# Expert mixture on TensorE tiles: up products in two row tiles of 64, down products and gate in column tiles of 64 and 48, experts in pairs

## The chip, the core and the metric

The kernel runs on one core of a Trainium2 chip. The metric is the device time of the whole program in microseconds; the time before is the median of three runs. A profile is one further execution, with its own time. Engines are named as the profile names them: PE is TensorE's matmuls and PEld its weight loads, DVE is VectorE, ACT is ScalarE, POOL is GpSimd, SP is the queue that issues the transfers of this stage.

## What is computed

The program is a tower of five stages on 8 images of 3136 tokens with 64 channels, all in float32: window attention, time mixing, an expert choice, a two-layer recurrence, and last a mixture of eight experts. Only the last stage is changed. Cut to that stage, the reference is:

```
h = h + recurrence(layernorm(h))                    # the stage before
xf = layernorm(h)                                   # N tokens x 64
probs = softmax(xf @ gate_w + gate_b)               # 8 experts
top2_vals, top2_idx = top_k(probs, 2)
cw = zeros(N, 8) with top2_vals at top2_idx
out = 0
for e in range(8):
    y = gelu(xf @ W1[e] + b1[e]) @ W2[e] + b2[e]    # 64 -> 128 -> 64
    out = out + cw[:, e] * y
h = h + out
```

Every token goes through all eight experts; the gates are zero for six of them.

## The kernel before

`expert_pairs` handles the tokens in 28 blocks. A block is 112 token positions (`TB`) of all 8 images, so a tile of tokens is 112 partitions by 512 columns (`BC`), 64 for each image. After the layer norm PE transposes the block in four pieces (`turn`, L1218), two images at a time, so that `xT` has the 64 channels of an even image on partitions 0 to 63 and those of an odd image on partitions 64 to 127, with 448 columns (`HALF_TOK`, four images of 112 tokens).

For an expert e there are two up products (`up`, L1236), one for the even images and one for the odd ones. Both run over all 128 partitions of `xT`; the weights `w1[0]` and `w1[1]` hold zeros in the half that isn't wanted. Each gives 128 hidden units by 448 columns in a PSUM bank of its own (`p_h[side]`). ACT applies GELU to each and writes `hT` (L1295). The down products (`down`, L1244) turn that round: for each of the 8 images the 128 by 112 piece of `hT` is the stationary operand and the 64 columns of `w2` move, which gives 112 tokens by 64 channels. DVE multiplies the 112 by 512 result with the gates into `weighted` (`weigh`, L1374), and POOL adds it up in `acc` (`accumulate`, L1403). The gate product (`gate`, L1229) has a 112-token piece of `xT` as stationary operand. The bias of the down products comes as one more product of the turned gates with `b2` (`bias`, L1270), which DVE adds to the hidden state (L1381); the sum of that and `acc` (L1385) is stored.

Every float32 matmul of the program stands in the trace as two weight loads and two matmuls (two passes), so an up product is two PE rows and the down products of an expert are sixteen.

The order on each engine is written out by hand: `pipeline(engine, [(lag, stage), ...], n)` runs, in step t, every listed stage for block t minus lag, in the order of the list. What is "block i" for a stage of lag 2 is therefore "block i + 1" for one of lag 1 in the same step. For 24 of the 31 steps it is a hardware loop with two steps to a turn. The lists before are:

```
PE:   (2, turn_gates), (2, first_experts), (1, gate), (2, other_experts), (2, bias), (0, turn)
ACT:  (2, copy_gates), (2, gelu 0..2), (1, exp), (2, gelu 3..7), (0, copy_turned)
```

`first_experts` is up 0, up 1, down 0; `other_experts` alternates up e and down e - 1. There are two banks for the up products, two `hT`, two banks for the down products (`p_y`) and two `weighted`, all used alternately by expert; the bias product has a bank of its own, `p_bias`. The gates of a block are made by DVE in two stages: `choose` (thirteen small operations on 112 by 64, each waiting for the one before) finds the two best experts, ACT takes the exponential in between (`exp`, with a table load before it and one after it), and `make_gates` scales them. `turn_gates` on PE (L1263) and `copy_gates` on ACT turn them for the bias product.

## Time and profile before

| | |
|---|---|
| median of three runs | 5032.09 us (5030.96 to 5034.8) |
| the profiled execution | 5034.42 us, span 5032.6 us |
| share of time busy in the span: PE, PEld, DVE, ACT, POOL | 94%, 79%, 36%, 39%, 16% |
| the changed stage: first transfer of its input to the end of the span | 4225.75 us to 5032.6 us |

The span is the profiled program from its first to its last instruction. Busy shares of the span mix five stages. In a row of the trace, "128*112 128x64" is a matmul over 128 rows with 112 stationary columns and 64 moving ones; a matmul's duration runs from its start to its modelled end, and the next one can start long before that. In a merged row of the timeline the time is from the first start to the last end.

### The profile page before, as it was taken

The numbers are of one execution on the slowest core, as the hardware profiler recorded it, in microseconds if no ns is written. First come the engines' busy times: TensorE is split into PE (matmuls) and PEld (weight loads), VectorE is DVE, ScalarE is ACT, GpSimd is POOL, SyncE is SP. The second block draws the span as 40 slices with busy tenths as digits, with TensorE's granted clock in tenths as the row PEclk, the third lists the DMA queues.
The fourth block names the chain that finished last, engine by engine and source line by source line (L and its number), as shares of the span: only waits on it lengthen the run. The fifth ranks groups of instructions, "written<-read, shape, count | busy, mean of one in ns | idle before, by whom it ended". The sixth has DMA issues, their size and how long they took to land. (4 is left out here: it accounts for less than half of the span.)

```text
span 5032.6 us, 586133 instructions
## 1 busy us (share of the span) xinstructions
PE 4736.6 (94%) x271220; PEld 3953.7 (79%) x271220; DVE 1809.5 (36%) x4639; ACT 1948.7 (39%) x7566; POOL 787.1 (16%) x624
## 2 busy tenths in 40 slices
PE   8979998999997999999999999999999997999999
PEld 6766665444444999999999999999999996777777
DVE  5755555888885111111111111111111112455554
ACT  3421111223322444444444444444444443444454
POOL 1113332222221000000000000000000001444444
PEclk9989998999997999999999999999999998999999
DMA  1110000000000000000000000000000000000000
GB/s 41 41 31 1 0 0 10 8 9 9 9 7 19 5 5 5 5 5 5 5 5 5 5 5 5 5 5 5 5 5 5 5 5 24 19 15 18 15 18 11
DMA packets 112170, 50.86 MB, mean 10 GB/s; under 512 B 99901, under 2 KB 100862, under 8 KB 112110
## 3 DMA queue, kind: packets, MB, share of 16 engines
q1 hardware_dynamic: 110222, 48.17, 4.3%
q10 hardware_dynamic: 1888, 1.87, 0.1%
q8 instruction: 41, 0.67, 0.1%
q14 instruction: 19, 0.16, 0.0%
HBM read 30.68 MB, written 19.27 MB: 10 GB/s over the span
## 5 line engine op out<-in xcount | busy, mean ns | idle before, releaser
L1022 PE MATMUL bank<-rn_h,rn_w_hh 128*32 128x8 f32 x200960 | 2408.5, 179 | 85.8 <-ACT rn_h L1147 78.2
L1022 PEld LDWEIGHTS bank<-rn_h,rn_w_hh 128*32 128x32 f32 x200960 | 2130.7, 111 | 120.8 <-ACT rn_h L1147 113.3
L1147 ACT ACTIVATE rn_h<-bank 128x16 f32<-128x16 f32 x6280 | 1151.8, 183 | 1470.8 <-PE bank L1022 1231.5
L1022 PE MATMUL bank<-rn_h,rn_w_up 128*32 128x32 f32 x25120 | 597.9, 201 | 0.0
L1135 DVE COPY rn_late<-rn_h 128x64 f32<-128x64 f32 x784 | 145.4, 185 | 1094.8 <-ACT rn_h L1147 1094.8
L1118 DVE TENSOR_TENSOR rn_fc<-bank,rn_fc_bias 64x64 f32<-64x64 f32 x393 | 85.1, 216 | 1206.6 <-PE bank L1050 1206.6
L1244 PEld LDWEIGHTS bank<-ep_m_w,ep_m_hT 128*112 128x112 f32 x3584 | 383.8, 179 | 75.7 <-issue 66.8
L1022 PEld LDWEIGHTS bank<-rn_h,rn_w_up 128*32 128x32 f32 x25120 | 434.2, 110 | 4.2
L783 PE MATMUL bank<-ec_w_down,ec_hT 128*112 128x512 f32 x896 | 405.1, 600 | 29.2 <-DVE ec_weighted L904 29.2
L164 POOL MEMSET n_minus_half<- 112x8 f32 x4 | 0.4, 104 | 2674.3 <-POOLq L946 2631.4
L1295 ACT ACTIVATE ep_m_hT<-bank,ep_m_b 128x448 f32<-128x448 f32 x448 | 280.7, 633 | 287.1 <-PE bank L1236 265.2
L1244 PE MATMUL bank<-ep_m_w,ep_m_hT 128*112 128x64 f32 x3584 | 376.7, 260 | 0.0
L783 PEld LDWEIGHTS bank<-ec_w_down,ec_hT 128*112 128x112 f32 x896 | 154.8, 178 | 251.7 <-issue 194.8
L1374 DVE TENSOR_TENSOR ep_m_weighted<-bank,ep_m_gates 112x512 f32<-112x512 f32 x224 | 154.9, 691 | 336.0 <-PE bank L1244 224.5
L1022 PE MATMUL bank<-rn_rnn_x,rn_w_x 128*32 128x32 f32 x12592 | 261.6, 201 | 0.0
L139 POOL TENSOR_TENSOR n_squares<-n_centred 112x512 f32<-112x512 f32 x112 | 116.4, 1039 | 845.0 <-DVE n_centred L132 845.0
L1403 POOL TENSOR_TENSOR ep_acc<-ep_acc,ep_m_weighted 112x512 f32<-112x512 f32 x168 | 220.6, 1313 | 141.4 <-DVE ep_m_weighted L1374 141.4
L897 DVE TENSOR_REDUCE ec_chosen<-ec_weighted 112x64 f32<-112x512 f32 x224 | 226.8, 1023 | 0.0
L1236 PE MATMUL bank<-ep_xT,ep_m_w_even 128*128 128x448 f32 x448 | 220.6, 574 | 0.7 <-ACT ep_m_hT L1295 0.6
L1236 PE MATMUL bank<-ep_xT,ep_m_w_odd 128*128 128x448 f32 x448 | 206.6, 543 | 0.0
L170 POOL TENSOR_TENSOR n_rstd<-n_rstd,n_minus_half 112x8 f32<-112x8 f32 x112 | 184.0, 1643 | 17.4 <-DVE n_rstd L148 9.0
L1022 PEld LDWEIGHTS bank<-rn_rnn_x,rn_w_x 128*32 128x32 f32 x12592 | 178.4, 111 | 0.1
(186 smaller groups left out, 4693.2 us busy)
## 6 DMA issues: line engine op xcount, KB each, us to landing
rn_rnn_x<-normed_turned SPq DMA_DIRECT2D x787, 8.0 KB, 1.9
wa_x<-in_x SPq DMA_DIRECT2D x28, 448.0 KB, 4.5
normed_turned<-ec_xT_rnn SPq DMA_DIRECT2D x28, 224.0 KB, 2.7
rnn_out<-rn_fc SPq DMA_DIRECT2D x392, 16.0 KB
ep_rnn<-rnn_out SPq DMA_DIRECT2D x28, 224.0 KB, 2.7
out<-ep_result SPq DMA_DIRECT2D x28, 224.0 KB, 2.3
ec_w_down<-in_ffn_w_down SPq DMA_DIRECT2D x1, 512.0 KB, 3.9
rn_w_hh<-in_rnn_w_hh SPq DMA_DIRECT2D x2, 256.0 KB, 2.9
```

Source lines behind the costliest of these rows:

```text
L139: pool.tensor_tensor(self.squares[:, par], self.centred[:, par], self.centred[:, par], ALU.mult)\
L170: pool.tensor_tensor(self.rstd[:, par], self.rstd[:, par], self.minus_half[:], ALU.pow)\
L783: mm = pe.matmul(p_e[b % 2][0:TB, :], tokens_of(par, m, b), w_down[:, m], start=(m == 0), stop=(m == KH - 1))
L897: dve.tensor_reduce(chosen[:, b * C:(b + 1) * C], weighted[b % 2][:].rearrange("p e c -> p c e"), X, ALU.add).then_inc(chosen_ready, 1)
L1022: return pe.matmul(dst.rearrange("p t b -> p (t b)"), weights, moving, start=start, stop=False, skip_group_check=True, tile_position=(0, Q ...
L1135: dve.tensor_copy(late[:, :, part], h[1][:, :, part]).then_inc(copied, 1)
L1147: act.activation(h[layer][:, :, s % STEP_LOOP], sums[layer][s // GROUP % 2][:, :, s % GROUP], ACT.Tanh)\
L1236: pe.matmul(p_h[side][:, 0:HALF_TOK], w1[side][:, e], xT[par][:], start=True, stop=True)\
L1244: mm = pe.matmul(p_y[e % 2][0:TB, b * C:(b + 1) * C], hT[e % 2][:, b % 2, b // 2 * TB:(b // 2 + 1) * TB], w2[:, e * C:(e + 1) * C], start= ...
L1295: act.activation(hT[e % 2][:, side], p_h[side][:, 0:HALF_TOK], ACT.Gelu, bias=b1[:, e:e + 1])\
L1374: dve.tensor_tensor(by_batch(weighted[e % 2][:]), by_batch(p_y[e % 2][0:TB, :]), gates[par][:, e::EXPERTS].unsqueeze(2).broadcast_to([TB, ...
L1403: pool.tensor_tensor(acc[par][:], acc[par][:] if e > 1 else weighted[0][:], weighted[e % 2][:], ALU.add).then_inc(acc_ready, 1)
```

## The change

Six things are changed, all in `expert_pairs` and its inputs.

- **Up products.** The zero-padded weights are gone. One `w1` holds the 64 rows of weights twice, on partitions 0 to 63 and again on 64 to 127. The even images' product uses only the upper 64 rows of the array (row tile 0), the odd images' product only the lower 64 (row tile 64). An expert's pair of products waits once, not once a side, and writes two of now four banks. One `sem_inc` stands ahead of each pair.
- **Down products and gate.** The 112 tokens of a piece are split into 64 and 48, in column tiles at 0 and 64: two matmuls of 64 and 48 stationary columns in place of one of 112. The gate's moving operand has 16 columns in place of 128.
- **Order.** Experts go two by two: up 2 and 3, down 0 and 1, up 4 and 5, and so on. Up 0 and 1 of a block are made one step earlier, ahead of down 6 and 7 of the block before. On DVE the `weigh` stages go two by two as well, `choose` is cut into two halves, and `make_gates` goes behind the last `weigh`. The turn goes from the end of a step to the start of the next, which is the same place.
- **Buffers.** Four `hT` and four `weighted` in place of two. The gate product moves into free columns of bank 0, beside the turned block.
- **Bias.** `p_bias` is gone: the bias product goes into the bank of the down products that `weigh` of expert 6 has freed, and so waits for it, and `down` of expert 1 of the next block waits for the bias to be read.
- **ACT.** GELU of experts 2 to 5 ahead of `exp`, 6 and 7 and then 0 and 1 of the next block behind it.

```diff
-        p_x, p_gate, p_gT, p_bias = bank[0:4]
-        p_h, p_y = bank[4:6], bank[6:8]
+        p_x, p_gate, p_gT = bank[0], bank[0][0:TB, HALF_TOK:HALF_TOK + B * EXPERTS], bank[1]
+        p_h, p_y = bank[2:6], bank[6:8]
+        HALVES = ((0, C), (C, TB))
...
                 for p in range(PAIRS):
-                    mm = pe.matmul(p_gate[0:TB, 2 * p * EXPERTS:2 * p * EXPERTS + PW], xT[par][:, p * TB:(p + 1) * TB],
-                                   w_gate[:], start=True, stop=True)
+                    for lo, hi in HALVES:
+                        mm = pe.matmul(p_gate[lo:hi, 2 * p * EXPERTS:2 * (p + 1) * EXPERTS],
+                                       xT[par][:, p * TB + lo:p * TB + hi], w_gate[:], start=True, stop=True,
+                                       tile_position=(0, lo))
...
             def up(i, par, e):
+
+                wait_count(pe, h_ready, i, 2 * EXPERTS, 2 * e - 2)
+                pe.sem_inc(begun, 1)
                 for side in range(2):
-                    wait_count(pe, h_ready, i, 2 * EXPERTS, 2 * e + side - 1)
-                    pe.matmul(p_h[side][:, 0:HALF_TOK], w1[side][:, e], xT[par][:], start=True, stop=True)\
-                      .then_inc(h_mm, 1)
+                    rows = slice(side * C, side * C + C)
+                    mm = pe.matmul(p_h[e % 2 * 2 + side][:, 0:HALF_TOK], w1[rows, e], xT[par][rows],
+                                   start=True, stop=True, tile_position=(side * C, 0))
+                mm.then_inc(h_mm, 1)
...
                 for b in range(B):
-                    mm = pe.matmul(p_y[e % 2][0:TB, b * C:(b + 1) * C],
-                                   hT[e % 2][:, b % 2, b // 2 * TB:(b // 2 + 1) * TB], w2[:, e * C:(e + 1) * C],
-                                   start=True, stop=True)
+                    for lo, hi in HALVES:
+                        at = b // 2 * TB
+                        mm = pe.matmul(p_y[(par + e) % 2][lo:hi, b * C:(b + 1) * C],
+                                       hT[e % 4][:, b % 2, at + lo:at + hi], w2[:, e * C:(e + 1) * C],
+                                       start=True, stop=True, tile_position=(0, lo))
...
                 pe.wait_ge(gates_copied, i + 1)
-                wait_former(pe, partial, i, ago=1)
-                pe.matmul(p_bias[0:TB, :], gatesT[par][:], b2[:], start=True, stop=True).then_inc(bias_mm, 1)
-
-            pipeline(pe, [(2, turn_gates), (2, first_experts), (1, gate), (2, other_experts), (2, bias), (0, turn)], NBLK)
+                pe.wait_ge(weighted_ready, i * EXPERTS + (EXPERTS - 1))
+                pe.matmul(p_y[par][0:TB, :], gatesT[par][:], b2[:], start=True, stop=True).then_inc(bias_mm, 1)
...
+            pipeline(pe, [(1, turn), (2, turn_gates), (2, two(up, 2)), (1, gate), (2, two(down, 0)), (2, two(up, 4)),
+                          (2, two(down, 2)), (2, two(up, 6)), (2, two(down, 4)), (1, two(up, 0)), (2, two(down, 6)),
+                          (2, bias)], NBLK)
...
+            pipeline(act, [(1, copy_turned), (2, copy_gates), (2, gelu_some(2, 6)), (1, exp), (2, gelu_some(6, EXPERTS)),
+                           (1, gelu_some(0, 2))], NBLK)
...
-            pipeline(dve, [(3, finish), (2, weigh_some(0, 1)), (1, choose), (2, weigh_some(1, 3)), (0, add_rnn),
-                           (0, norm.bind_centre(dve)), (2, weigh_some(3, 4)), (0, norm.bind_sum(dve)),
-                           (1, make_gates), (2, weigh_some(4, EXPERTS))], NBLK)
+            pipeline(dve, [(2, weigh_some(0, 2)), (3, finish), (1, choose), (2, weigh_some(2, 4)), (0, add_rnn),
+                           (0, norm.bind_centre(dve)), (2, weigh_some(4, 6)), (0, norm.bind_sum(dve)),
+                           (1, choose_second), (2, weigh_some(6, EXPERTS)), (1, make_gates), (2, add_bias)], NBLK)
...
+            pipeline(pool, [(2, add_some(1, 4)), (0, norm.bind_square(pool)), (2, add_some(4, 6)),
+                            (0, norm.bind_scale(pool, turned)), (2, add_some(6, EXPERTS))], NBLK)
```

On PE the start of a step in the loop read like this before (each row is an instruction of the program, with its output's size; a float32 matmul is one row here; REGISTER_ALU and ISA rows set up a wait):

```order
L1263 MATMUL bank<-identity,ep_m_gates 64x112
L76 ISA
L1236 MATMUL bank<-ep_xT,ep_m_w_even 128x448
L1236 MATMUL bank<-ep_xT,ep_m_w_odd 128x448
L76 REGISTER_ALU
L1236 MATMUL bank<-ep_xT,ep_m_w_even 128x448
L76 REGISTER_ALU
L1236 MATMUL bank<-ep_xT,ep_m_w_odd 128x448
L1241 ISA
L76 ISA
L1244 MATMUL bank<-ep_m_w,ep_m_hT 112x64 x8
L1229 MATMUL bank<-ep_m_w_gate,ep_xT 112x128 x4
```

In the changed kernel the same place reads as follows; the last two rows stand there four times in turn, and behind them come the down products of expert 0 and 1, each as eight rows of 64x64 and eight of 48x64 in turn.

```order
L1221 MATMUL bank<-identity,n_xn 128x112 x4
L76 REGISTER_ALU
L1265 MATMUL bank<-identity,ep_m_gates 64x112
L76 ISA
L1243 MATMUL bank<-ep_xT,ep_m_w 128x448 x2
L76 REGISTER_ALU
L1243 MATMUL bank<-ep_xT,ep_m_w 128x448 x2
L1232 MATMUL bank<-ep_m_w_gate,ep_xT 64x16
L1232 MATMUL bank<-ep_m_w_gate,ep_xT 48x16
```

Between the turned gates and the first down products of a step there are now the up products of expert 2 and 3 and the gate product; the down products of expert 0 stood ahead of the gate product before.

On DVE the end of a step was this before: the gates of the next block, and then four times a weighing, of which the first two are shown.

```order
L1364 TENSOR_TENSOR ep_m_hot<-ep_m_hot,ep_m_inverse 112x64
L1336 REGISTER_ALU
L1366 TENSOR_TENSOR ep_m_gates<-ep_m_hot,ep_m_exps 112x64
L1371 REGISTER_ALU
L76 REGISTER_ALU
L1374 TENSOR_TENSOR ep_m_weighted<-bank,ep_m_gates 112x512
L1371 REGISTER_ALU
L76 REGISTER_ALU
L1374 TENSOR_TENSOR ep_m_weighted<-bank,ep_m_gates 112x512
```

In the changed kernel the gates are the last thing of a step but one:

```order
L1388 TENSOR_TENSOR ep_m_weighted<-bank,ep_m_gates 112x512
L1376 TENSOR_REDUCE ep_m_total<-ep_m_exps 112x8
L1347 REGISTER_ALU
L1377 RECIPROCAL ep_m_inverse<-ep_m_total 112x8
L1347 REGISTER_ALU
L1378 TENSOR_TENSOR ep_m_hot<-ep_m_hot,ep_m_inverse 112x64
L1347 REGISTER_ALU
L1380 TENSOR_TENSOR ep_m_gates<-ep_m_hot,ep_m_exps 112x64
L1395 ISA
L1395 TENSOR_TENSOR ep_result<-hidden,bank 112x512
```

The four operations of `make_gates` moved behind the weighing of expert 7, and the bias is added right behind them, with the final addition left for the next step.

## Rows read from the trace of the kernel before

**Rows 1.** The page: shares of the span by line, in the chain that ended last.

```profile
PE bank L1236 7%; PE bank L1244 7%; PE bank L1229 1%; PE bank L1270 0%; PE bank L1218 0%; PE bank L1263 0%; DMA ep_rnn<-rnn_out 0%; POOL n_rstd L170 0%; POOL n_xn L174 0%; POOL n_squares L139 0%; DVE n_centred L132 0%; DVE n_sumsq L145 0%; DVE hidden L1321 0%; DVE n_negmean L126 0%; POOLq L1162 0%
```

**Rows 2.** The chain in order of time: start us, us, what.

```profile
4307.58 3.10 PE bank L1244 x32
...
4859.04 3.10 PE bank L1244 x32
```

**Rows 3.** Stretches: length, busy PE, PEld, DVE, ACT, POOL, clock, DMA, GB/s.

```profile
4307.58:4859.04 551.46, 551.46 (x3523) 406.40 (x3522) 280.04 (x680) 271.21 (x420) 256.02 (x201) 1.00 0.06 17
4160.00:4200.00 40.00, 38.81 (x3751) 38.22 (x3745) 4.89 (x31) 17.71 (x97) 0.00 (x0) 1.00 0.03 5
```

**Rows 4.** Timeline of PE, one expert and the next: start us, us, instructions.

```profile
4606.07 0.97 PE L1236 MATMUL bank<-ep_xT,ep_m_w_even 128*128 128x448 f32 x2
...
4606.88 0.92 PE L1236 MATMUL bank<-ep_xT,ep_m_w_odd 128*128 128x448 f32 x2
4607.63 1.70 PE L1244 MATMUL bank<-ep_m_w,ep_m_hT 128*112 128x64 f32 x16
4609.16 0.97 PE L1236 MATMUL bank<-ep_xT,ep_m_w_even 128*128 128x448 f32 x2
```

**Rows 5.** Timeline of PE, end of one step and start of the next.

```profile
4613.82 1.06 PE L1270 MATMUL bank<-ep_m_b,ep_m_gatesT 128*112 128x512 f32 x2
4614.73 0.55 PE L1218 MATMUL bank<-identity,n_xn 112*128 112x112 f32 x4
4615.20 0.41 PE L1263 MATMUL bank<-identity,ep_m_gates 112*64 112x112 f32 x2
4615.54 0.64 PE L1236 MATMUL bank<-ep_xT,ep_m_w_even 128*128 128x448 f32 x1
```

**Rows 6.** Timeline of PE in earlier stages, whose matmuls have tile positions.

```profile
291.23 1.77 PE L256 MATMUL bank<-wa_w_qkv,wa_x 65*32 65x64 f32 x112
293.26 1.37 PE L270 MATMUL bank<-wa_key,wa_query 64*32 64x64 f32 x112 [0.26 <-issue]
294.64 3.92 PE L288 MATMUL bank<-wa_probT,wa_value 32*32 32x16 f32 x448
298.52 1.71 PE L246 MATMUL bank<-wa_x,wa_w_qkv 65*32 65x448 f32 x16
...
4222.92 0.42 PE L1050 MATMUL bank<-rn_w_fc,rn_late 128*32 128x64 f32 x8 [0.54 <-DVE rn_late L1135]
```

**Rows 7.** The matmuls of line L256: duration ns min, median, max, first and last start.

```profile
L256 PE MATMUL bank<-wa_w_qkv,wa_x x3136: 218/219/315, 13.9 to 325.4; 65*32 65x64 f32 x196
```

**Rows 8.** Timeline of ACT: one GELU, and later the exponential of a step.

```profile
4599.52 0.63 ACT L1295 ACTIVATE ep_m_hT<-bank,ep_m_b 128x448 f32<-128x448 f32 x1
...
4623.70 1.28 ACT L1301 ACT_TABLE_LOAD   x1
...
4624.99 0.26 ACT L1301 ACTIVATE ep_m_exps<-ep_m_shifted 112x64 f32<-112x64 f32 x1
...
4625.27 1.28 ACT L1295 ACT_TABLE_LOAD   x1
...
4626.56 1.16 ACT L1295 ACTIVATE ep_m_hT<-bank,ep_m_b 128x448 f32<-128x448 f32 x2
```

**Rows 9.** Groups of DVE, 20 steps: busy us, mean ns, idle before them.

```profile
L1374 DVE TENSOR_TENSOR ep_m_weighted<-bank,ep_m_gates 112x512 f32<-112x512 f32 x160 | 110.6, 691 | 225.3 <-PE bank L1244 141.6 <-POOL ep_acc L1403 75.7 <-DVE ep_m_gates L1366 4.2
...
L1353 DVE TENSOR_REDUCE ep_m_top<-ep_m_second 112x8 f32<-112x64 f32 x20 | 4.4, 220 | 0.7
```

**Rows 10.** Timeline of PE: first and second full step, last down and bias products.

```profile
4252.34 0.64 PE L1263 MATMUL bank<-identity,ep_m_gates 112*64 112x112 f32 x2
...
4284.26 0.41 PE L1263 MATMUL bank<-identity,ep_m_gates 112*64 112x112 f32 x2
...
5023.19 3.27 PE L1244 MATMUL bank<-ep_m_w,ep_m_hT 128*112 128x64 f32 x32
...
5026.29 1.06 PE L1270 MATMUL bank<-ep_m_b,ep_m_gatesT 128*112 128x512 f32 x2
```

More of the change, by code:

```diff
@@ L1165, in expert_pairs @@
         norm = Norm(nc, ctx, hidden, "n4")
-        w1 = [sb(f"m_w1_{which}", [PW, EXPERTS, MHID]) for which in ("even", "odd")]
+        w1 = sb("m_w1", [PW, EXPERTS, MHID])
         b1 = sb("m_b1", [MHID, EXPERTS])
         w2 = sb("m_w2", [MHID, EXPERTS * C])
-        w_gate = sb("m_w_gate", [PW, PW])
+        w_gate = sb("m_w_gate", [PW, 2 * EXPERTS])
         gate_bias, order = sb("m_gate_bias", [TB, B * EXPERTS]), sb("m_order", [TB, B * EXPERTS])
@@ L1173, in expert_pairs @@
         xT = [sb(f"xT4{p}", [PW, HALF_TOK]) for p in range(2)]
-        hT = [sb(f"m_hT{p}", [MHID, 2, HALF_TOK]) for p in range(2)]
+        hT = [sb(f"m_hT{e}", [MHID, 2, HALF_TOK]) for e in range(4)]
         logits, shifted, second = (sb(f"m_{n}", [TB, B * EXPERTS]) for n in ("logits", "shifted", "second"))
@@ L1216, in turn @@
                 wait_former(pe, turned_copied, i, ago=1)
+                wait_former(pe, shift_done, i, ago=1)
                 for p in range(PAIRS):
@@ L1247, in down @@
-                mm.then_inc(y_mm, 1)
-            def first_experts(i, par):
-                for e in range(2):
-                    up(i, par, e)
-                down(i, par, 0)
-            def other_experts(i, par):
-                for e in range(2, EXPERTS):
-                    up(i, par, e)
-                    down(i, par, e - 1)
-                down(i, par, EXPERTS - 1)
+                    for lo, hi in HALVES:
[3 more added lines that the diff above has]
+                                       start=True, stop=True, tile_position=(0, lo))
@@ L1289, in gelu @@
                 if is_first(i):
-                    act.wait_ge(loaded, 8 * 16)
+                    act.wait_ge(loaded, 7 * 16)
                 for e in range(first, last):
-                    wait_count(act, y_mm, i, EXPERTS, e - 1)
+                    wait_count(act, y_mm, i, EXPERTS, e - 3)
+                    act.wait_ge(h_mm, i * EXPERTS + (e + 1))
                     for side in range(2):
-                        act.wait_ge(h_mm, i * 2 * EXPERTS + (2 * e + side + 1))
-                        act.activation(hT[e % 2][:, side], p_h[side][:, 0:HALF_TOK], ACT.Gelu, bias=b1[:, e:e + 1])\
-                           .then_inc(h_ready, 1)
+                        act.activation(hT[e % 4][:, side], p_h[e % 2 * 2 + side][:, 0:HALF_TOK], ACT.Gelu,
+                                       bias=b1[:, e:e + 1]).then_inc(h_ready, 1)
             def exp(i, par):
@@ L1307, in copy_gates @@
                    .then_inc(gates_copied, 1)
-            pipeline(act, [(2, copy_gates), (2, lambda i, par: gelu(i, par, 0, 3)), (1, exp),
-                           (2, lambda i, par: gelu(i, par, 3, EXPERTS)), (0, copy_turned)], NBLK)
+            gelu_some = lambda first, last: lambda i, par: gelu(i, par, first, last)
+            pipeline(act, [(1, copy_turned), (2, copy_gates), (2, gelu_some(2, 6)), (1, exp), (2, gelu_some(6, EXPERTS)),
+                           (1, gelu_some(0, 2))], NBLK)
         @block.vector
@@ L1341, in choose @@
                 if is_first(i):
-                    dve.wait_ge(loaded, 8 * 16)
+                    dve.wait_ge(loaded, 7 * 16)
                 then = counter(i, 0)
                 dve.wait_ge(gate_mm, i + 1)
-                then(dve.tensor_tensor(logits[:], p_gate[0:TB, 0:B * EXPERTS], gate_bias[:], ALU.add))
+                then(dve.tensor_tensor(logits[:], p_gate, gate_bias[:], ALU.add))
                 then(dve.tensor_reduce(top[:], by_batch(logits[:]), X, ALU.max))
```

40 lines of the change are left out of this document (24 added, 16 removed).

## The prediction, made before the changed kernel had run

> **What bounds the kernel now.** I read the page's chain first: it ends in the mixture stage, and names almost nothing there but the up and down products [rows 1]. The chain in order of time repeats: the last 32 down matmuls of a step come back after 20 steps 551.46 us later, 27.57 us a step [rows 2]. The stretches say how full the engines are: PE is busy for all of those 551.46 us, at full clock, while a step has 280.04 / 20 = 14.0 us of DVE, 13.6 of ACT and 12.8 of POOL [rows 3]. So PE is the bound of this stage, alone, and what shortens PE shortens the step until the next engine or a circle of waits takes over.
>
> What a step is made of: an expert takes 3.09 us (4606.07 to 4609.16), half of it two up products (0.75 us for the second, from 4606.88 to 4607.63, so 0.376 us for each pass of 448 columns), and 1.53 us sixteen down matmuls (4607.63 to 4609.16), 0.096 each [rows 4]. Eight experts are 24.7 us; bias, turn and turned gates are 4613.82 to 4615.54, 1.72 us [rows 5]. What is left of 27.57, 1.15, is the gate with its eight matmuls and short waits.
>
> **The tiles on PE.** The trace has no tile of 64 columns and no pair of row tiles of 448 columns, so both are bounded by tiled matmuls of earlier stages [rows 6].
> - *Column tiles side by side.* The sixteen L246 matmuls sit in four column tiles: one after the other they would take 16 x 0.376 = 6.0 us and took 1.71, four passes of 0.376 and the last one's tail. L256 does 112 matmuls of 64 columns, four tiles wide, in 1.77 us: less the last one's own 0.22 [rows 7], 28 rounds of 0.056. L1050 has two tiles, 64 columns apart: eight matmuls in 0.42 us, 0.20 without the tail, for four rounds of 0.056 where seven gaps would be 0.39.
> - *What a round of the down products costs.* Before, the 0.096 us went with loading 112 stationary columns, as 64 moving columns alone run at 0.056 (L256). For 64 stationary columns the load is 0.096 x 64 / 112 = 0.055. I take 0.058 a round: an expert is 16 x 0.058 = 0.93 us, before 1.53. Bounds: 0.056, and 0.096 if the two tiles' loads queue up (then nothing is gained). The gate is 8 rounds, 0.46.
> - *Row tiles.* L270 uses two row halves by four column tiles: 112 matmuls in 1.37 us, about 1.16 without the tail, 10.4 ns each, where L256 with one row half needs 14. So row halves do run side by side, at least 14 / 10.4 = 1.35 times as fast; the small matmuls of L288 come every 8.4 ns, so L270 is near what the issue allows, and 448 columns have no such limit. An up pair costs 0.752 us (both sides at once) to 1.504 / 1.35 = 1.11 us; I take 0.752, since the four tiles of L246 with the same 448 columns lost nothing.
> - *Changes of tiling.* A step has nine (full to row, four times row to column, three times back, column to full). L288 starts 0.01 us after the modelled end of L270, L246 0.04 before that of L288: a change waits roughly for the matmul in flight, 0.10 to 0.20 us more than the usual gap. I take 0.15, together 1.35 us.
> The Trainium skill's page "TensorEngine Tiling (Array Packing)", section Key Properties, says that a change of tiling mode drains the engine; the trace agrees, and going in pairs halves the number.
>
> PE's work in a step becomes 1.72 + 8 x 0.752 + 8 x 0.93 + 0.46 + 1.35 = 17.0 us, 10.6 less than 27.57.
>
> **What takes over.** POOL keeps 12.8 us. ACT: one GELU takes 0.63 us, and two whose inputs wait already 1.16, so the next one adds 0.53, sixteen 8.5 us; with two table loads of 1.28, the exponential of 0.26 [rows 8] and two copies, about 12.2. DVE has the same 34 operations, 14.0 us, and gaps between dependent ones (0.7 us over 20 steps before L1353, so 0.035 each [rows 9]): 15.2 us. No engine alone gets to 17.0. But there is a circle, and I walked a step, with time 0 where PE ends the bias of block A - 1:
> - DVE ends `make_gates` near 0.95, and `add_bias` 0.7 us later. PE has turned block B by then (0.4) and waits: the turned gates are next on PE, and everything of the step is queued behind them. They run to 1.35.
> - up 2 and 3: 0.15 + 1.50, to 3.0. Gate: 0.15 + 0.46, to 3.65. down 0: 0.93, to 4.6; DVE sees it at 4.8. From gates ready to the first `weigh` that is 3.85 us, and DVE has only `add_bias` in it: it idles 3.1 us.
> - From there DVE is late for everything: `weigh` 0 and 1, `finish` and the first half of `choose` go to 8.65, `weigh` 2 and 3, the residual and the centring to 12.65, `weigh` 4 and 5, the sum and the second half of `choose` to 17.1, `weigh` 6 to 17.8. PE runs ahead (down 5 done at 12.9, up 1 of the next block at 14.65 after GELU of expert 7 behind the exponential, down 7 at 16.65) and stops at the bias, which needs `weigh` 6: 17.85 to 18.75. `make_gates` ends at 19.5, and the circle closes.
> So the period is DVE's 15.2, plus 3.1 of idling, plus 0.2 waiting for down 1, plus 0.2 for the loop's branch and the like: 18.7 us. ACT's exponential with its loads makes up 1 late, but PE has 1.2 us of room there. POOL ends the norm of the next block near 19.0, just covered by the wait for the gates.
>
> **The sum.** From the first turned gates (4252.34) to the end of the last bias (5026.29 + 0.86) are 774.8 us of before, 31.9 of them in the first step [rows 10]. After: the first step, partly at the low clock, 21; 25 steps of 18.7 are 467.5; the last two lack DVE work for later blocks, 17.3 and 15: 520.8. That is 254 us less. The profiled execution of before took 5034.4 us, 1.8 more than its span and 2.3 more than the median, so 5034.4 - 254.0 - 2.3 = 4778 against the median; I say 4780. The norm that fills the pipeline before 4252 stays, and one 512 KB load less ahead of it is hidden behind that norm.
>
> **Rivals.** Each time is 5032.1 - 774.8, plus 25 periods, plus the three odd steps, which grow with the period.
> - *The row halves overlap only in part.* 1.11 us an up pair: PE 17.0 + 8 x 0.36 = 19.9, with 0.6 waiting for the gates 20.5: about 4830. For: L270 doesn't show better than 1.35. Against: L246 at 448 columns. 15 in 100.
> - *One kind of tile doesn't overlap at all.* Row halves in turn: PE 23.0, period 23.6, about 4916; the column tiles' loads in turn: 0.096 a round, PE 17.0 + 136 x 0.038 = 22.2, period 22.8, about 4894. Against: all of [rows 6]. The change then does half of what it says. 8 in 100.
> - *Slower: the weight loads of column tiles don't run under matmuls.* A round is then 0.055 and 0.041 of loading and 0.056 of streaming, 0.152 us; 128 rounds are 19.5 us in place of 7.4, PE 29.1, about 5072. It decides from a round of 0.14 us on, where PE's sum reaches 27.57. Against it stand L256's rounds of 0.056 us, four column tiles in one row group. 3 in 100.
> The page "TensorE: Matmul & The Clock Gate", section The mechanism, in the Trainium skill says that weight loads overlap running matmuls only in another row group, which column tiles do not have. By that rule this rival would be the forecast; the trace disagrees, with 0.056 us a round.
> - *Less idling.* If the changes of tiling cost nothing and DVE starts earlier, 17.3 us, about 4741. 5 in 100.
>
> **How the numbers follow.** My forecast has 69 in 100: its period is 18.0 to 19.7 us, as the changes cost 0.1 or 0.2, and as DVE loses more beside a POOL that is now busy 70% of the time instead of 46%; 4760 to 4805. The first and the last rival add 20 in 100. The range 4745 to 4860 holds nearly all of these. Faster by over 0.2% (10 us, about what a measurement of this kernel can tell from no change) in all cases but the slower rival: faster 0.96, no change 0.01, slower 0.03.
>
> **What will show it right or wrong.** Periods of 18.7 us in the chain; sixteen-round down groups of 0.93 us and a tail; two up pairs in 1.5 us and a tail; DVE without idle time but for about 3 us ahead of the first `weigh`; PE stopped at the turned gates and at the bias. It is wrong if up pairs take 1.1 us or more, if the granted clock drops from 1.00 at PE's new pauses (at 4160 to 4200 us, 32-column tiles with waits kept 1.00 [rows 3]), or if an exponential that comes late makes PE the later one.

## The result, and the profile after

The changed kernel takes 4908.01 us (median of four runs, 4902.62 to 4912.8); before, run beside it, takes 5032.37. The ratio is 0.9752, with a 95% interval of 0.9735 to 0.9769: faster, but by 124 us where 252 were forecast, and 48 us above the top of the range. The profiled execution took 4902.62 us, span 4900.8.

The chain in order of time (start us, us, what) still repeats, but no longer with down products only:

```profile
4382.75 3.29 PE bank L1243 x8
...
4860.91 3.29 PE bank L1243 x8
```

That is 478.16 us for 20 steps, 23.9 us a step, where [rows 2] give 27.57 and the forecast was 18.7. The miss is in this number: the prediction's own sum is 5032.1 - 774.8 = 4257.3 us ahead of the stage, plus 25 periods, plus 53.3 us for three odd steps, and with 23.9 in it gives 4908.

The same stretch (length, busy PE, PEld, DVE, ACT, POOL, clock, DMA, GB/s):

```profile
4382.75:4860.91 478.16, 402.57 (x6243) 257.96 (x6242) 349.60 (x681) 251.53 (x420) 264.25 (x200) 0.86 0.06 19
```

The reader is to see two things beside [rows 3]. DVE has 349.60 / 20 = 17.5 us a step for the same operations that took 14.0. And the clock is 0.86, where it was 1.00.

One step on PE (timeline, as in [rows 4, 5]; in brackets the idle time ahead and its releaser):

```profile
4603.90 1.77 PE L1243 MATMUL bank<-ep_xT,ep_m_w 64*128 64x448 f32 x8
4605.61 2.08 PE L1257 MATMUL bank<-ep_m_w,ep_m_hT 128*64 128x64 f32 x64
4607.62 1.77 PE L1243 MATMUL bank<-ep_xT,ep_m_w 64*128 64x448 f32 x8
...
4613.37 2.08 PE L1257 MATMUL bank<-ep_m_w,ep_m_hT 128*64 128x64 f32 x64
4617.95 1.42 PE L1272 MATMUL bank<-ep_m_b,ep_m_gatesT 128*112 128x512 f32 x2 [2.50 <-DVE ep_m_weighted L1388]
4619.16 0.95 PE L1221 MATMUL bank<-identity,n_xn 112*128 112x112 f32 x4
4621.39 0.63 PE L1265 MATMUL bank<-identity,ep_m_gates 112*64 112x112 f32 x2 [1.27 <-DVE ep_m_gates L1380]
4621.95 3.36 PE L1243 MATMUL bank<-ep_xT,ep_m_w 64*128 64x448 f32 x8
```

The tiles do what was forecast: from start to start two experts' up products take 1.71 us and two experts' down products 2.01. Inside them the passes of both sides together start 0.376 us apart and the rounds of the down products 0.057; what is left is 0.20 us for each change of tiling. PE stops twice a step, 2.50 us ahead of the bias product and 1.27 ahead of the turned gates. After these stops the same up products take 3.29 us in place of 1.71. The granted clock says why (stretches of PE, columns as above; the two stops and what lies between and behind them):

```profile
4615.40:4617.90 2.50, 0.05 (x1) 1.00 0.00 0
4617.90:4619.20 1.30, 1.25 (x3) 0.78 0.00 0
4619.20:4621.90 2.70, 1.43 (x7) 0.50 0.00 0
```

It falls from 1.00 (2.4 GHz) to 0.50 (1.2 GHz) during the bias product, which follows the 2.50 us stop in this step. One step earlier the up products lie in a stretch at 0.50, and the down products behind them at 1.00 again:

```profile
4599.70:4601.30 1.60, 1.60 (x6) 0.50 0.00 0
4601.90:4603.90 2.00, 2.00 (x69) 1.00 0.00 0
```

DVE's groups over the 20 steps (busy us, mean ns, idle before them):

```profile
L1388 DVE TENSOR_TENSOR ep_m_weighted<-bank,ep_m_gates 112x512 f32<-112x512 f32 x160 | 104.9, 687 | 111.7 <-PE bank L1257 103.3 <-DVE ep_m_hot L687 4.2 <-DVE ep_m_hot L1370 4.2
L1332 DVE TENSOR_TENSOR hidden<-hidden,ep_rnn 112x512 f32 x20 | 29.4, 1468 | 0.0
L1380 DVE TENSOR_TENSOR ep_m_gates<-ep_m_hot,ep_m_exps 112x64 f32<-112x64 f32 x20 | 26.1, 1307 | 0.7
L1378 DVE TENSOR_TENSOR ep_m_hot<-ep_m_hot,ep_m_inverse 112x64 f32<-112x64 f32 x20 | 20.5, 1025 | 0.7
L1368 DVE TENSOR_TENSOR ep_m_second<-ep_m_second,ep_m_top 112x64 f32<-112x64 f32 x20 | 19.7, 983 | 0.7
L1358 DVE TENSOR_TENSOR ep_m_shifted<-ep_m_logits,ep_m_top 112x64 f32<-112x64 f32 x20 | 15.9, 794 | 0.7
...
L687 DVE TENSOR_TENSOR ep_m_hot<-ep_m_key,ep_m_last 112x64 f32<-112x64 f32 x40 | 9.0, 225 | 1.4
```

`weigh` (L1388) costs what it did [rows 9]. Four small operations take 0.8 to 1.3 us, while L687, of the same kind and shape, takes 0.225; the residual takes 1.47 and not about 0.68. What they share is seen where POOL and DVE stand side by side, at the end of a step. POOL's row of the timeline, in two windows:

```profile
4618.57 1.27 POOL L1419 TENSOR_TENSOR ep_acc<-ep_acc,ep_m_weighted 112x512 f32<-112x512 f32 x1
...
4619.91 1.26 POOL L1419 TENSOR_TENSOR ep_acc<-ep_acc,ep_m_weighted 112x512 f32<-112x512 f32 x1
```

and DVE's:

```profile
4618.89 1.02 DVE L1378 TENSOR_TENSOR ep_m_hot<-ep_m_hot,ep_m_inverse 112x64 f32<-112x64 f32 x1
4619.95 1.31 DVE L1380 TENSOR_TENSOR ep_m_gates<-ep_m_hot,ep_m_exps 112x64 f32<-112x64 f32 x1
```

POOL's first addition ends at 4619.84 and L1378 at 4619.91; the second ends at 4621.17 and L1380 at 4621.26. Each of these DVE operations, with two operands in SBUF, ends only when the addition that began before it is over. The Trainium skill has this rule, on its page "SBUF — State Buffer", section Who interferes with whom: VectorE's second SBUF input shares a port with GpSimd, whoever begins first holds it for its whole instruction, and outside VectorE's two-port modes an operation with one input in SBUF does not contend, nor does a tensor_reduce. The trace agrees: `weigh` reads PSUM and SBUF and keeps its 0.687 us, and the sum L126, a tensor_reduce that runs beside an addition, takes 0.67 us with or without one.

Two more operations are held, with a single operand in SBUF: the scalings of the norm, L128 and L148, both a TENSOR_SCALAR on 112 by 8. L128 begins at 4611.05 and ends at 4611.46, just behind an addition that ends at 4611.43. Here they take 0.41 and 0.51 us, and 0.17 each where POOL is idle. By the rule just given they would have to run in a two-port mode; whether they do, the trace doesn't show. They were held in the kernel before as well (0.40 and 0.50 us), and so their excess, together 0.57 us a step, stood in the 14.0 us of [rows 3] already.

The profile of before had the same effect, and the prediction missed it. There POOL's addition can be the one held up. POOL's timeline, kernel before:

```profile
4601.04 1.56 POOL L1403 TENSOR_TENSOR ep_acc<-ep_acc,ep_m_weighted 112x512 f32<-112x512 f32 x1 [1.53 <-DVE ep_m_weighted L1374]
...
4608.61 1.26 POOL L1403 TENSOR_TENSOR ep_acc<-ep_acc,ep_m_weighted 112x512 f32<-112x512 f32 x1
```

DVE's timeline, kernel before:

```profile
4600.79 0.68 DVE L1321 TENSOR_TENSOR hidden<-hidden,ep_rnn 112x512 f32 x1
...
4606.20 0.23 DVE L1364 TENSOR_TENSOR ep_m_hot<-ep_m_hot,ep_m_inverse 112x64 f32<-112x64 f32 x1
```

The residual had begun 0.25 us earlier, so POOL's addition took 1.56 us in place of 1.26. The small operations with two operands in SBUF fell between additions, which came one at a time. L1364 at 4606.20 ran inside POOL's power operation (L170, 4605.89 to 4607.54) and still took 0.23 us.

### The profile page after: what moved, and what is told of

It reads as the page before. It is cut to its first block and busy times, and to the rows that moved or that the text cites. A ratio compares the mean times of both kernels' runs of the same rounds, so it can differ in the third digit from the quotient of the medians.

```text
span 4900.8 us, 593477 instructions
## 1 busy us (share of the span) xinstructions
PE 4510.4 (92%) x275028; PEld 3737.5 (76%) x275028; DVE 1901.7 (39%) x4639; ACT 1926.8 (39%) x7566; POOL 798.4 (16%) x624
## 3 DMA queue, kind: packets, MB, share of 16 engines
q10 hardware_dynamic: 1744, 1.28, 0.1%
## 5 line engine op out<-in xcount | busy, mean ns | idle before, releaser
L1305 ACT ACTIVATE ep_m_hT<-bank,ep_m_b 128x448 f32<-128x448 f32 x448 | 250.2, 634 | 121.1 <-PE bank L1243 120.8
L1257 PEld LDWEIGHTS bank<-ep_m_w,ep_m_hT 128*48 128x48 f32 (+1 forms) x7168 | 220.9, 130 | 54.8 <-DVE ep_m_weighted L1388 31.3
L1243 PE MATMUL bank<-ep_xT,ep_m_w 64*128 64x448 f32 x896 | 247.0, 666 | 0.8
L1257 PE MATMUL bank<-ep_m_w,ep_m_hT 128*48 128x64 f32 (+1 forms) x7168 | 236.1, 223 | 0.0
L1388 DVE TENSOR_TENSOR ep_m_weighted<-bank,ep_m_gates 112x512 f32<-112x512 f32 x224 | 147.3, 687 | 158.6 <-PE bank L1257 148.2
L170 POOL TENSOR_TENSOR n_rstd<-n_rstd,n_minus_half 112x8 f32<-112x8 f32 x112 | 184.1, 1644 | 14.5 <-DVE n_rstd L148 9.1
L1123 DVE TENSOR_TENSOR bank<-rn_rnn_bias 128x64 f32<-128x64 f32 x786 | 175.1, 223 | 3.4 <-PE bank L1077 3.4
```

The lines of the kernel that those rows point to most:

```text
L170: pool.tensor_tensor(self.rstd[:, par], self.rstd[:, par], self.minus_half[:], ALU.pow)\
L1123: dve.tensor_tensor(sums[1][side].rearrange("p j t b -> p j (t b)"), term(0), term(1), ALU.add)\
L1243: mm = pe.matmul(p_h[e % 2 * 2 + side][:, 0:HALF_TOK], w1[rows, e], xT[par][rows], start=True, stop=True, tile_position=(side * C, 0))
L1257: mm = pe.matmul(p_y[(par + e) % 2][lo:hi, b * C:(b + 1) * C], hT[e % 4][:, b % 2, at + lo:at + hi], w2[:, e * C:(e + 1) * C], start=True, ...
L1305: act.activation(hT[e % 4][:, side], p_h[e % 2 * 2 + side][:, 0:HALF_TOK], ACT.Gelu, bias=b1[:, e:e + 1]).then_inc(h_ready, 1)
L1388: dve.tensor_tensor(by_batch(weighted[e % 4][:]), by_batch(p_y[(par + e) % 2][0:TB, :]), gates[par][:, e::EXPERTS].unsqueeze(2).broadcast_ ...
```

## The experiments

The theory to test: DVE's operations held by POOL's additions, and the clock that falls after the stop which they lengthen, together make the step 5.2 us longer than forecast. The rivals: only one of the two matters, or the order of the work is at fault whatever DVE's operations cost. Each kernel edits the changed one unless it is said otherwise; ratios are against before, run on the same chip (5035.43, 5035.97 and 5038.51 us in the three groups).

**Keep PE busy in its stops.** Products whose results nobody reads, eight rows of PE ahead of the wait at the bias and four ahead of the turned gates:

```diff
+            def idle_work(n):
+                for _ in range(n):
+                    pe.matmul(bank[1][0:TB, 2 * TB:512], ident[:, 0:TB], w2[:, 0:512 - 2 * TB], start=True, stop=True)
...
+                idle_work(2)
                 pe.wait_ge(gates_ready, i + 1)
...
                 pe.wait_ge(gates_copied, i + 1)
+                idle_work(4)
```

> Edit: in the changed kernel PE gets matmuls that nobody reads (into free columns of the bank of the turned gates, 288 columns each): four ahead of the wait for the bias, two ahead of the wait for the turned gates. Nothing else differs. Clock theory: the changed kernel's step of 23.9 us has PE waiting 2.5 us before the bias, and the granted clock is 0.50 from there through the up products of expert 2 and 3, which take 3.3 us in place of 1.7. With the pause filled the clock stays at 1.00, DVE's idle time ahead of its first weighing falls by about 2 us a step, the step is 21.9 to 22.2 us, the run about 4855 us. Port theory alone (DVE operations held up by POOL, clock of no account): no change, 4908 us. Rival that the pause itself is what costs: no change or slower by the added matmuls, 4908 to 4950 us.

Measured 4863.83 us, ratio 0.9659 (0.9643 to 0.9676). Timeline of PE:

```profile
4402.91 1.77 PE L1243 MATMUL bank<-ep_xT,ep_m_w 64*128 64x448 f32 x8
...
4418.56 2.19 PE L1271 MATMUL bank<-ep_m_w,identity 128*112 128x288 f32 x8
4421.15 1.11 PE L1278 MATMUL bank<-ep_m_b,ep_m_gatesT 128*112 128x512 f32 x2 [0.39 <-DVE ep_m_weighted L1394]
...
4424.91 1.77 PE L1243 MATMUL bank<-ep_xT,ep_m_w 64*128 64x448 f32 x8
```

The step is 22.0 us, as expected, the clock is 1.00 and the up products are back to 1.71, while the two operations of L1378 and L1380 keep their 1.03 and 1.31 us. So the clock costs 1.9 us a step. The other 3.3 us above the forecast of 18.7 are left for the holding, which the next run takes away.

**Shorter additions on POOL.** It adds 16 of 512 columns, so most of the sum of experts is missing:

```diff
-                    pool.tensor_tensor(acc[par][:], acc[par][:] if e > 1 else weighted[0][:], weighted[e % 4][:],
-                                       ALU.add).then_inc(acc_ready, 1)
+                    pool.tensor_tensor(acc[par][:, 0:16], acc[par][:, 0:16] if e > 1 else weighted[0][:, 0:16],
+                                       weighted[e % 4][:, 0:16], ALU.add).then_inc(acc_ready, 1)
```

> Edit: POOL's additions of the weighted experts cover 16 of the 512 columns (this leaves most of the sum out; the rest of acc is set to zero once), so that POOL is nearly always free. Port theory: the five DVE operations with both inputs in SBUF that took 0.8 to 1.5 us in the changed kernel (shifted, hidden, second, hot, gates) fall back to 0.22 and 0.68 us, DVE loses 3.5 us a step and the step is 20.4 us or less, 4810 us; as PE's pauses shrink with it to under 1 us, the clock may stay up as well, and then the step is near 18.7 us, 4780 us. Rival: these operations are slow for another reason (their place, a wait of ACT's): their times stay, and the run stays at 4908 us within 10.

Measured 4753.66 us, ratio 0.9441 (0.9426 to 0.9457). A stretch of 300 us and two of DVE's groups in it:

```profile
4400.00:4700.00 300.00, 294.32 (x5244) 199.59 (x5239) 220.25 (x570) 209.30 (x354) 98.97 (x169) 1.00 0.09 26
```

```profile
L1332 DVE TENSOR_TENSOR hidden<-hidden,ep_rnn 112x512 f32 x17 | 11.6, 681 | 0.0
...
L1380 DVE TENSOR_TENSOR ep_m_gates<-ep_m_hot,ep_m_exps 112x64 f32<-112x64 f32 x17 | 3.8, 225 | 0.6
...
L128 DVE TENSOR_SCALAR n_negmean<-n_negmean 112x8 f32<-112x8 f32 x17 | 2.9, 173 | 0.6
L148 DVE TENSOR_SCALAR n_rstd<-n_sumsq 112x8 f32<-112x8 f32 x17 | 2.9, 172 | 0.6
```

All five operations have their old durations, PE is busy for 98% of the time, and the step is 17.9 us. The time is 26 us below even the lower of the two expected: L128 and L148 have come down too, and DVE is busy for 13.1 us a step where 14.0 were reckoned with. The clock stays at 1.00 with nothing done for it: PE waits 0.2 us at most for a weighing or a gate. So in this order of work the holding is the root and the clock follows from it. The edit also takes 7 us of work a step from POOL, but neither DVE nor PE had waited for POOL in the changed kernel by more than 0.4 us a time.

**Small blocks in PSUM.** `logits`, `second` and `hot` go to free columns of bank 1, so that their operations have one SBUF operand; the turned gates move to bank 0, which takes three more waits on PE:

```diff
-        logits, shifted, second = (sb(f"m_{n}", [TB, B * EXPERTS]) for n in ("logits", "shifted", "second"))
+        logits, second, hot = (bank[1][0:TB, at:at + B * EXPERTS] for at in (128, 192, 256))
+        shifted = sb("m_shifted", [TB, B * EXPERTS])
...
-        p_x, p_gate, p_gT = bank[0], bank[0][0:TB, HALF_TOK:HALF_TOK + B * EXPERTS], bank[1]
+        p_x, p_gate, p_gT = bank[0], bank[0][0:TB, HALF_TOK:HALF_TOK + B * EXPERTS], bank[0]
```

> Edit: logits, second and hot live in a PSUM bank instead of SBUF (the turned gates move to the bank of the turned block, which adds two waits), so that four of the five slowed DVE operations have at most one input in SBUF; POOL does all its work. Port theory in its exact form (two inputs in SBUF while POOL reads SBUF): shifted, second, hot and gates take 0.22 to 0.25 us, hidden stays at 1.4 to 1.5 us; DVE 2.7 us a step less, step 21.2 us with the clock still low in its first part (4832 us) or 19.3 us with the clock up (4780 us). If DVE is slowed by POOL whatever its operands are: no change of those durations, 4908 us.

Measured 4833.51 us, ratio 0.9600 (0.9584 to 0.9616). DVE's groups in 300 us:

```profile
L1336 DVE TENSOR_TENSOR hidden<-hidden,ep_rnn 112x512 f32 x15 | 22.0, 1465 | 0.0
L685 DVE SCALAR_TENSOR_TENSOR ep_m_key<-ep_m_shifted,ep_m_order 112x64 f32<-112x64 f32 x15 | 7.8, 520 | 0.5
L1382 DVE TENSOR_TENSOR bank<-bank,ep_m_inverse 112x64 f32<-112x64 f32 x15 | 3.5, 232 | 0.5
...
L1384 DVE TENSOR_TENSOR ep_m_gates<-bank,ep_m_exps 112x64 f32<-112x64 f32 x15 | 3.4, 224 | 0.5
```

The operand's place alone brings the operation of L1378 (here L1382) from 1.03 to 0.23 and that of L1380 (here L1384) from 1.31 to 0.22 us; the residual, still with two operands in SBUF, stays at 1.47. L685 now begins where the held operation stood and has become a held one itself, 0.52 in place of 0.225. The step is 20.5 us and the clock 1.00. That the time is the 4832 us expected for a low clock is luck: the clock was up, for which 4780 was expected. Part of the gain goes into new waits: POOL's norm is queued behind two additions, and the moved gates wait for the copy of the turned block. PE's timeline:

```profile
4422.24 0.60 PE L1223 MATMUL bank<-identity,n_xn 112*128 112x112 f32 x4 [0.63 <-POOL n_xn L174]
4423.57 0.41 PE L1269 MATMUL bank<-identity,ep_m_gates 112*64 112x112 f32 x2 [0.72 <-ACT ep_xT L1300]
```

**Another order.** Down 0 and 1 open the step, the turned gates come late, and up 2 and 3 are made a step ahead too. This removes the circle that the prediction had walked, in which `weigh` 0 waits behind the turned gates:

```diff
-            pipeline(pe, [(1, turn), (2, turn_gates), (2, two(up, 2)), (1, gate), (2, two(down, 0)), (2, two(up, 4)),
-                          (2, two(down, 2)), (2, two(up, 6)), (2, two(down, 4)), (1, two(up, 0)), (2, two(down, 6)),
+            pipeline(pe, [(1, turn), (2, two(down, 0)), (1, gate), (2, two(up, 4)), (2, two(down, 2)), (2, two(up, 6)),
+                          (2, turn_gates), (2, two(down, 4)), (1, two(up, 0)), (2, two(down, 6)), (1, two(up, 2)),
...
-            pipeline(act, [(1, copy_turned), (2, copy_gates), (2, gelu_some(2, 6)), (1, exp), (2, gelu_some(6, EXPERTS)),
-                           (1, gelu_some(0, 2))], NBLK)
+            pipeline(act, [(1, copy_turned), (2, gelu_some(4, 6)), (1, exp), (2, copy_gates), (2, gelu_some(6, EXPERTS)),
+                           (1, gelu_some(0, 4))], NBLK)
```

> Edit: PE and ACT order alone. PE: turn, down 0 and 1, gate, up 4 and 5, down 2 and 3, up 6 and 7, turned gates, down 4 and 5, up 0 and 1 of the next block, down 6 and 7, up 2 and 3 of the next block, bias; ACT to match. It takes the turned gates, the up products and the gate product out of the path from gates to the first weighing, and fills most of PE's pause. Circle theory: DVE's idle time of 5.6 us a step falls to 0.5, the step is DVE's own 17.5 + 0.85 + 0.5 = 18.9 us, and up to 19.5 if POOL hits more operations; 4770 to 4790 us. If PE's tiled products themselves were the bound, no gain: 4908 us.

Measured 4795.04 us, ratio 0.9521 (0.9505 to 0.9537), a little above what was expected; 19.5 us a step. DVE is busy for 267.84 of 300 us, and its wait ahead of `weigh` has all but gone:

```profile
L1388 DVE TENSOR_TENSOR ep_m_weighted<-bank,ep_m_gates 112x512 f32<-112x512 f32 x123 | 80.6, 686 | 18.4 <-PE bank L1257 15.3 <-DVE ep_m_hot L687 3.2
L1332 DVE TENSOR_TENSOR hidden<-hidden,ep_rnn 112x512 f32 x15 | 22.0, 1469 | 0.0
```

The held operations stay as long, and the kernel is DVE's: 17.4 us of work a step, the gaps and 1.2 of waiting. The new order is worth 113 us with the holding left as it is. Not all of that is the circle: PE's long stop is gone too, its waits are 1.1 us at most and the clock is 1.00, and the clock alone was worth 44 us in the first run. So holding brings the low clock only together with the old order.

**Both.** The new order with the three blocks in PSUM (the waits for bank 0 fitted to the new order):

> Edit: both earlier edits at once, PE and ACT in the order of order, and logits, second and hot in PSUM. If port and circle are separate costs, DVE has 15.2 us of work and about 0.8 more for the residual addition that POOL still holds up, PE 17.0 us: the step is PE's, 17.3 to 18.0 us, the run 4735 to 4755 us. Rival: in the run psum POOL's layer norm of the next block had become late (queued behind the additions of expert 4 and 5), and the turn waited for it; if that stays, the step is 18.5 to 19 us and the run 4770 to 4785 us, hardly better than order.

Measured 4765.64 us, ratio 0.9465 (0.9449 to 0.9481), 18.3 us a step. It is 142 us faster than the changed kernel, and only the next one, 3 us below it and within its interval, is as fast among those that compute everything. It came out between the two theories. PE is busy for 281.10 of 300 us and waits once a step, timeline:

```profile
4423.85 2.07 PE L1245 MATMUL bank<-ep_xT,ep_m_w 64*128 64x448 f32 x8 [1.04 <-ACT ep_m_hT L1308]
```

**The exponential later.** On ACT the exponential, with 1.28 us of table load on either side, stands ahead of the GELUs for which that row waits. In the last kernel it goes behind those of experts 6 and 7:

```diff
-            (2, gelu_some(4, 6)), (1, exp), (2, copy_gates), (2, gelu_some(6, EXPERTS)),
+            (2, gelu_some(4, 6)), (2, copy_gates), (2, gelu_some(6, EXPERTS)), (1, exp),
```

> The last version of the new order with three small blocks in PSUM, with the exponential on ACT moved behind GELU of experts 6 and 7. If the two table loads of 1.28 us and the exponential ahead of these GELUs are what delays up 0 and 1 of the next block (1.04 us a step on PE), the step falls from 18.4 to about 17.4 us and the time from 4766 to about 4740 (4732 to 4750), with PE busy over 97% of a step. If the delay only moves on, to up 2 and 3 of the next block or to the gates that need the exponential, the time stays within 5 us of 4766.

Measured 4762.21 us, ratio 0.9452 (0.9436 to 0.9467): no real gain. The delay only moved on. PE's timeline now has it at up 2 and 3 of the next block, and no longer at up 0 and 1 (4406.54):

```profile
4406.54 1.87 PE L1245 MATMUL bank<-ep_xT,ep_m_w 64*128 64x448 f32 x8
...
4411.44 2.08 PE L1245 MATMUL bank<-ep_xT,ep_m_w 64*128 64x448 f32 x8 [1.01 <-ACT ep_m_hT L1308]
```

**Which tile is worth what.** The next three kernels have the changed kernel's order of work, not the new one of the last three, whatever their expectations call it. First the up products as they were before (zero-padded weights over 128 rows):

```diff
-                    rows = slice(side * C, side * C + C)
-                    mm = pe.matmul(p_h[e % 2 * 2 + side][:, 0:HALF_TOK], w1[rows, e], xT[par][rows],
-                                   start=True, stop=True, tile_position=(side * C, 0))
+                    mm = pe.matmul(p_h[e % 2 * 2 + side][:, 0:HALF_TOK], w1[side][:, e], xT[par][:],
+                                   start=True, stop=True)
```

> Edit: the changed kernel with its new order, column tiles kept, but the up products as before (zero-padded weights on all 128 rows, one side after the other). By the sizes read from the changed kernel's trace (an up pair is 0.75 us tiled and 1.50 untiled) PE's sum is 23.0 us, and the turned gates are still waited for at the start of a step: 23.6 to 24.3 us, 4915 to 4935 us. So the row tiles would be worth almost nothing in the changed kernel, since DVE's circle of 23.9 us is as long. If the two tilings add up (row tiles worth half of PE's saving), it is 60 to 100 us slower than the changed kernel: 4970 to 5010 us.

Measured 4942.69 us, ratio 0.9816 (0.9799 to 0.9832), 24.6 us a step: 8 us above the range for little worth of row tiles, and 27 below the other.

The other way round, row tiles for the up products, and down products and gate with all 112 columns at once:

```diff
-                    for lo, hi in HALVES:
...
-                        mm = pe.matmul(p_y[(par + e) % 2][lo:hi, b * C:(b + 1) * C],
-                                       hT[e % 4][:, b % 2, at + lo:at + hi], w2[:, e * C:(e + 1) * C],
-                                       start=True, stop=True, tile_position=(0, lo))
+                    mm = pe.matmul(p_y[(par + e) % 2][0:TB, b * C:(b + 1) * C],
+                                   hT[e % 4][:, b % 2, b // 2 * TB:(b // 2 + 1) * TB], w2[:, e * C:(e + 1) * C],
+                                   start=True, stop=True)
```

> The changed order with row tiles for the up products and no column tiles: sixteen down matmuls of 112 stationary columns an expert, eight for the gate. If row tiles save what the pairs of the changed kernel show (0.85 us an expert where two padded products took 1.50), PE has 4 x 1.71 + 8 x 1.53 + 0.77 + about 2.4 = 22.3 us a step. The waits for the turned gates (1.4 us a step) stay, as in the runs without row tiles, so 23.0 to 23.7 us a step: 4890 to 4920 us. If DVE, not PE, has long been the later one, as in the changed kernel, the time is nearer that kernel's: then it is within 20 us of 4908, the column tiles are worth nothing in the changed kernel, and PE waits for the weighed products. Clock 1.00 expected, since the longer down products fill the pause at the bias.

Measured 4924.31 us, ratio 0.9777 (0.9761 to 0.9793), 24.0 us a step, 4 us above the range. That is also within 20 us of 4908, but not for the reason given there: PE is busy for 282.42 of 300 us and is not waiting for weighed products. And with both edits, no tile at all:

> Edit: the changed kernel's order, buffers and waits, with no tiles at all (up products, down products and gate each on the whole array as before; the gate's moving operand stays at 16 columns). What the order alone does: PE is the bound with 27.5 us, always busy, clock at 1.00, and the wait for the turned gates at the start of a step adds up to 1.3 us, since the gates are now made last: 27.6 to 28.8 us a step, 5032 to 5065 us. If the order by itself were a gain, it would be under 5020 us.

Measured 5057.74 us, ratio 1.0043 (1.0026 to 1.0059), as expected. The pairs' order without tiles is slower than before by 22 us. Its PE timeline has the reason, a wait that before did not have:

```profile
4430.25 0.40 PE L1260 MATMUL bank<-identity,ep_m_gates 112*64 112x112 f32 x2 [1.43 <-DVE ep_m_gates L1375]
```

So row tiles alone take 133 us off this kernel, column tiles alone 115, and both together 150, not 248. One kind takes the step from 28.7 to 24.6 or 24.0 us while PE is busy for some 282 of 300 us; the second finds the held operations, DVE's circle and the low clock in its way.

**Tiles without pairs.** The kernel before, with its order, two `hT` and two `weighted`, and only the tiles put in (up products write two banks, so an expert waits for the GELUs of the one before). Of the edit the up products are shown; down products and gate change as in the changed kernel:

```diff
-                    wait_count(pe, h_ready, i, 2 * EXPERTS, 2 * e + side - 1)
-                    pe.matmul(p_h[side][:, 0:HALF_TOK], w1[side][:, e], xT[par][:], start=True, stop=True)\
-                      .then_inc(h_mm, 1)
+                    rows = slice(side * C, side * C + C)
+                    mm = pe.matmul(p_h[side][:, 0:HALF_TOK], w1[rows, e], xT[par][rows],
+                                   start=True, stop=True, tile_position=(side * C, 0))
```

> Edit: the kernel before with the tiles alone: one w1 on both halves, up pairs in row tiles (one wait and one sem_inc for a pair, two banks), down products and gate in column tiles; order, buffers and stages as before. PE's sum is 17.0 us and seven more changes of tiling, 18.1 us, but with two banks an up pair waits for both GELUs of the expert before: 0.75 + 0.15 + 0.2 + 1.16 us an expert, 2.3, so eight take 18.3 us and the step is 21 to 22.5 us, 4850 to 4890 us. DVE's gates come in the middle of a step there, so no circle through them. If the pairs order was needed for the gain, it is slower than the changed kernel, over 4920 us.

Measured 4938.6 us, ratio 0.9811 (0.9795 to 0.9827), mostly 24.0 us a step and up to 24.9: 49 us above what was expected, and only 31 behind the changed kernel. So the order in pairs with its buffers, slower by itself, is worth that much once the tiles are in. Its waits in 300 us (in total, times, longest) are of another kind:

```profile
DVE ep_m_weighted L1383 <- POOL ep_acc L1412: 69.3, 44, 2.3
...
PE bank L1242 <- ACT ep_m_hT L1304: 53.0, 70, 1.9
```

An up pair waits for ACT to empty its banks and `weigh` waits for POOL to empty its buffer. The five operations are not held there: their groups have 225 ns and 681 ns. With two buffers `weigh` often waits for an addition to end; that what follows it on DVE therefore meets none is likely, but no run tests it.

## Why the prediction was right in direction and wrong in size

- **"An up pair ... 0.752", "a round ... 0.058", "I take 0.15" a change.** The first two are right, and the third is at the upper bound of its range, 0.20. Two up pairs were to take 0.15 + 1.50 = 1.65 us and took 1.71; two experts' down products 0.15 + 1.86 = 2.01 and took 2.01, where a little luck is in it, as 0.20 + 1.81 gives the same. The rivals with a part or no overlap are refuted, and so is the slower one: column tiles' weight loads run under matmuls, 0.057 us a round, against the rule that the prediction quoted from the page "TensorE: Matmul & The Clock Gate", section The mechanism, of the Trainium skill. The run with short additions has PE busy for 294.32 of 300 us in steps of 17.9: 17.6 us a step where the sum said 17.0.
- **"DVE has the same 34 operations, 14.0 us ... 15.2 us".** The step that failed: this term was taken over from the kernel before and is 17.5 us in the changed one. The operations are the same, but five of them read two operands in SBUF and now begin while POOL adds. By their mean times they are 4.0 us longer a step; DVE's busy time grew by 3.5, since products back to back overlap a little in the rows. The prediction had "DVE loses more beside a POOL that is now busy 70% of the time" only as a part of the spread of its range, whose top is 1.0 us a step above its forecast, and as no rival. Their durations came from a trace in which these five did not meet POOL's additions.
- **The circle, "3.85 us", "it idles 3.1 us".** Right, but for the clock. The wait for down 0 and 1 was to be 3.1 + 0.2 us; it is 103.3 / 20 = 5.2, as the turned gates and up 2 and 3 in it run at half clock. The run that keeps PE busy has 45.5 us of it in 300 / 22.0 = 13.6 steps, 3.3 a step. The run with short additions has 3.3 as well, yet its step is 17.9 and not the forecast 18.7: its DVE is busy for 0.9 us less than the 14.0 of the sum, 0.57 of that at L128 and L148.
- **The clock: "wrong if ... the granted clock drops from 1.00 at PE's new pauses".** The second term that failed. It was named as a sign and priced at nothing. The clock fell after a stop of 2.50 us where 1.2 was forecast, and that cost 1.9 us a step. The row that was to carry it, 4160 to 4200 us [rows 3], has PE busy for 38.81 of 40 us; the rest is 1.2 us in all, in six waits of 0.2, and no such stop.
- **The sum.** 18.7 + 3.5 + 1.9 is 24.1; measured 23.9. The two are not independent, since without the holding the clock does not fall. Taking both and the holding at L128 and L148 away gives 6.0 us a step, 23.9 to 17.9.
- **"POOL ends the norm ... just covered", ACT "about 12.2".** POOL has 13.2 us a step and ACT 12.6, and neither bounds the changed kernel; both came up as soon as DVE was relieved.
- **The odd steps, "21", "17.3 and 15", and the norm that "stays".** The first step took 21.3 us and the last two 34.5, 2.2 more than forecast. From the first turned block to the first turned gates it took 2.8 us less, which was not forecast. There 1.0 is the gate product, 1.01 us in place of 2.02 at the low clock, and 1.8 are DVE's, whose residual follows the first half of `choose` and no longer all of it. The two nearly cancel.

## What to carry to other kernels

A duration holds for the neighbours that the operation had in the trace. Where a change lets VectorE and GpSimd run more at the same time, list the VectorE operations with two operands in SBUF, see what GpSimd will be running when each begins, and add up to one GpSimd instruction for each; an operand in PSUM avoided it here. Look also for operations that are held already: two TENSOR_SCALARs with one operand in SBUF were. When the bound engine is made faster, price its new stops twice, once as time and once at half clock for what comes behind them, and walk the circle again with the next engine's real durations.

## What the runs showed of the hardware

- Matmuls with 64-row tiles side by side at 448 columns overlap fully: four products, eight rows of PE, in 1.71 us where the kernel without tiles took 3.06 ([rows 4] have 1.5 for two).
- A change of tiling costs about 0.20 us: 1.71 us for four passes of 0.376, and 2.01 us for 32 rounds of 0.057.
- In the changed kernel a stop of 2.50 us was followed by a granted clock of 0.50 until the next step's up products were through, about 7 us in which PE was partly idle. Kernels whose stops were 1.0 to 1.6 us long had 1.00 in the 300 us read of each (the blocks in PSUM, the new order, row or column tiles alone). In the changed kernel's own first steps a stop of 1.68 us (ahead of 4263.07) kept 1.00, and one of 2.06 (ahead of 4283.62) was followed by 0.50 for some 3 us; with tiles without pairs, one of 1.94 (ahead of 4483.31) was too. The length of one stop does not decide alone when the clock falls: after one of 2.57 us (ahead of 4305.36) the bias product still took 1.11 us at full clock, and the up products behind the next stop, of 1.86, took 3.36.
- A held VectorE operation with two operands in SBUF ends just behind GpSimd's instruction, 0.07 and 0.09 us for the small ones, so that 0.225 us becomes up to 1.3. The reverse holds too (1.26 becoming 1.56). A TENSOR_SCALAR on 112 by 8 with one operand in SBUF is held as well, 0.17 becoming 0.41 and 0.51.
- GpSimd's power operation on 112 by 8 (L170, 1.65 us) held no VectorE operation that lies inside it, as 4606.20 in the kernel before; it was not tested by itself.
